# Winograd convolution on one core: transformed rows without gaps, read by each matmul as one run

## The chip, the cores and the metric

The kernel runs on one core of a Trainium2 chip. The metric is device time in microseconds (us) of one execution. The median of three executions of the kernel before is 1513.2 us (1512.68 to 1513.95).

## The reference

The input x has 32 images of 192 channels, each 56 by 56, in fp32. It is group-normalized (32 groups of 6 channels, eps 1e-5, no scale and no shift), convolved 3 by 3 with padding 1 to 192 channels, a bias is added, and x itself is added to the result:

```python
g = v.reshape(B_, G, C_ // G, H_, W_)
m = jnp.mean(g, axis=(2, 3, 4), keepdims=True)
s = jnp.var(g, axis=(2, 3, 4), keepdims=True)
gn = ((g - m) / jnp.sqrt(s + eps)).reshape(v.shape)

out = jnp.einsum('bkl,ok->bol', cols, weight) + bias[None, :, None]
x = x + out
```

`cols` are the 192 * 9 patches of the zero-padded normalized image.

## The kernel before

**What is computed.** The convolution uses a one-dimensional Winograd form, F(4,3), along the rows of the image: four output rows are made from six input rows. Six linear combinations of the input rows ("points", `POINTS`) are multiplied with six combinations of the weights and combined into four output rows. Along a row the convolution stays direct: three shifts `kx` of the same transformed row.

**Two images at a time.** There are 16 pairs of images. Channels 0 to 127 of the first image are unit A, those of the second unit B, and channels 128 to 191 of both together, 64 partitions each, are unit R. Each pair takes four steps j with `TILES = (4, 3, 4, 3)` tiles of four output rows, so a step makes 16 or 12 output rows of 56 columns. Steps are numbered k, 64 in all.

**A unit's way through the engines.** On DVE (vector engine), `differences` (L625), `quads` (L636) and `transform` (L648 to L656) make the six points of a unit in `v`, 24 or 18 rows of 56 fp32. ACT (scalar engine) writes `high` (L479), the fp16 rounding of `v` times the inverse deviation; DVE writes `low` (L664), the fp16 rest, to `va` for A and B and to `vr` for R. `va` and `vr` are laid out as [tile, point, 58 columns] in fp16: every row has a zero cell before and behind its 56 values, so rows of the same point in successive tiles are 6 * 58 cells apart. SP issues eight DMAs per step (`stack`, L265 to L268) that lay high and low parts of `vr` above each other in `st`, the operand of 128 rows for the 64 left-over channels.

**Products.** On PE (the matmul engine), `stage_of_products` (L337 to L364) runs for each step, for three stages and for A, B and R. A stage has two chains, one for each of two points s, and each chain adds up 14 matmuls in one PSUM bank: for each kx three with `va` (high weights and high data, low weights and high data, high weights and low data), in that order of kx, then three with `st` and `ur` (kx 0, 1, 2), one with `ul` (kx 2) and one with `us` (kx 0). The moving operand is

```python
return va[:, kp, i, part, 0:n, s, kx:kx + W]
```

that is n rows of 56 columns (n is 4 or 3), 224 or 168 columns, written to consecutive PSUM columns. For R each matmul is a pair, one for each image, on two halves of 64 output columns of the array. A step so has 3 * 3 * 28 = 252 matmuls in a row, a pair counted as one.

**Back.** ACT copies each finished pair of banks to `prod` (`copy_stage`, L491), DVE combines (`halve` L672, `rows` L687 to L690), adds bias and x (`add_x`, L698), and SP stores. While PE works on step k, DVE and ACT make the operands of step k+1 and finish step k-1.

**What sets the order.** The order of each engine's instructions is written out by hand in the `body` functions; engines meet by semaphores. PE waits before a stage 0 for `low_ready` and `stacked`, and before every stage for `copied` of the same unit's previous stage. Statistics of the next pair of images run on ACT in steps 1 and 2 of each pair (`sum_x`, `sum_squares`), with a few tiny matmuls on PE (L332).

Of the kernel before, what the change touches and what calls it, by code (L numbers as in the profile page):

```python
# [50 lines left out]
P = 128  # L51
IMAGES, CH, H, W = 32, 192, 56, 56
# [7 lines left out]
OUT = 4  # L60
POINTS = OUT + 2
TILES = (4, 3, 4, 3)
STEPS = len(TILES)
FIRST_ROW = [OUT * sum(TILES[:j]) for j in range(STEPS)]
MAXT = max(TILES)
WP = W + 2
assert OUT * sum(TILES) == H


SLOT = {1: 0, 3: 1, 2: 2, 4: 3, 0: 4, 5: 5}  # L70
# [23 lines left out]
def preact_conv(nc, x, w_cols, bias, matrices, identity, out):  # L94

    with ExitStack() as ctx:
        def sb(name, shape, dt=F32):
            return ctx.enter_context(nc.sbuf_tensor(name, shape, dt))

        def sem(name):  # L100
# [1 line left out]

        xt = sb("xt", [P, 2, 3, H + 2, W])

        diff = sb("diff", [P, MAXT, OUT, W])
        quad = sb("quad", [P, MAXT, 2, W])
        v = sb("v", [P, MAXT, POINTS, W])

        va = sb("va", [P, 2, 2, 2, MAXT, POINTS, WP], F16)
        vr = sb("vr", [P, 2, MAXT, POINTS, WP], F16)  # L110
        st = sb("st", [P, 2, 2, 2, MAXT, POINTS, WP], F16)

        prod = sb("prod", [P, 3, STAGES, CHAINS, MAXT * W])
        rest = sb("rest", [P, 3, CHAINS, MAXT * W])
# [51 lines left out]
        low_rest = st[:, 1].rearrange("p i a t s c -> p (i a t s c)")[:, 0:POINTS * PLANE]\  # L166
# [51 lines left out]
        def u_parts(c, stage):  # L218
# [5 lines left out]
            return (high_[:, slots].rearrange("p s k o -> p s (k o)"),  # L224
                    low_[:, slots].rearrange("p s k o -> p s (k o)"), planes, f)

        block = ctx.enter_context(nc.Block())


        @block.sync  # L230
        def _(sp):
# [23 lines left out]

            def stack(j, sp_):

                n = TILES[j] * POINTS * WP
                for i in (0, 1):
                    mine = slice(i * REST, (i + 1) * REST)  # L260
                    high = vr[mine, 0].rearrange("p t s c -> p (t s c)")
                    low = vr[mine, 1].rearrange("p t s c -> p (t s c)")
                    s1 = st[:, sp_, i, 0].rearrange("p t s c -> p (t s c)")
                    s2 = st[:, sp_, i, 1].rearrange("p t s c -> p (t s c)")
# [61 lines left out]
        def _(pe):  # L326
# [10 lines left out]
            def stage_of_products(stage, t, j):  # L337

                n, kp = TILES[j], j % 2
                images = (t,) if t != R else (0, 1)  # L340
                couts = slice(0, P) if t != R else slice(P, CH)
                for chain in range(CHAINS):
                    s = CHAINS * stage + chain

                    def parts(i, part, kx):
                        return va[:, kp, i, part, 0:n, s, kx:kx + W]

                    def stacks(i, which, kx):
                        return st[:, kp, i, which, 0:n, s, kx:kx + W]

                    terms = []
                    for kx in range(KX):
                        terms += [(ua[:, 0, s, kx, couts], parts, 0, kx),
                                  (ua[:, 1, s, kx, couts], parts, 0, kx),
                                  (ua[:, 0, s, kx, couts], parts, 1, kx)]
                    terms += [(ur[:, s, kx, couts], stacks, 0, kx) for kx in range(KX)]
                    terms += [(ul[:, s, couts], stacks, 0, KX - 1), (us[:, s, couts], stacks, 1, 0)]
                    for i_term, (lhs, tile_of, which, kx) in enumerate(terms):
                        for i in images:
                            at = slice(0, P) if t != R else slice(i * REST, (i + 1) * REST)  # L360
                            mm = nc.tensor.matmul(ps[at, CHAINS * t + chain, 0:n * W], lhs, tile_of(i, which, kx),  # L361
                                                  start=(stage == 0 and i_term == 0),
                                                  stop=(i_term == len(terms) - 1), skip_group_check=stage > 0)
                mm.then_inc(products, 1)  # L364
# [39 lines left out]
        def _(act):  # L404
# [69 lines left out]
            def high(k, t, par, j):  # L474

                n = TILES[j]
                act.wait_ge(v_ready, 3 * k + FORWARD[t] + 1)
                to = va[:, j % 2, t, 0, 0:n] if t != R else vr[:, 0, 0:n]
                nc.scalar.mul(to[:, :, :, 1:1 + W].rearrange("p t s c -> p (t s) c"),  # L479
                              v[:, 0:n].rearrange("p t s c -> p (t s) c"), rstd[:, par, t:t + 1])\  # L480
                  .then_inc(high_ready, 1)

            def copy_stage(stage, k, t, j):

                n, c = TILES[j] * W, t // 2
# [106 lines left out]
        def _(dve):  # L592
# [38 lines left out]

# [7 lines left out]
            def transform(k, t, par, j):  # L639
                n = TILES[j]  # L640
                dve.wait_ge(diffed, 3 * k + FORWARD[t] + 1)
                if t != R:
                    dve.wait_ge(low_ready[(R, A)[t]], k + 1)
                elif k:
                    dve.wait_ge(low_ready[B], k)
                d01 = diff[:, 0:n, 0:2].rearrange("p t i c -> p t (i c)")
                d23 = diff[:, 0:n, 2:4].rearrange("p t i c -> p t (i c)")
                nc.vector.scalar_tensor_tensor(v[:, 0:n, 4:6].rearrange("p t i c -> p t (i c)"), d01, -4.0, d23,  # L648
                                               ALU.mult, ALU.add)
                for i, sign in ((3, ALU.add), (4, ALU.subtract)):  # L650
                    nc.vector.scalar_tensor_tensor(v[:, 0:n, SLOT[i]], diff[:, 0:n, 1], 2.0, diff[:, 0:n, 2],  # L651
                                                   ALU.mult, sign)
                dve.wait_ge(quaded, 3 * k + FORWARD[t] + 1)
                nc.vector.scalar_tensor_tensor(v[:, 0:n, SLOT[1]], quad[:, 0:n, 1], mean6[:, par, t:t + 1],  # L654
                                               quad[:, 0:n, 0], ALU.add, ALU.add)
                nc.vector.tensor_tensor(v[:, 0:n, SLOT[2]], quad[:, 0:n, 1], quad[:, 0:n, 0], ALU.subtract)\  # L656
                  .then_inc(v_ready, 1)

            def low(k, t, par, j):
                n = TILES[j]  # L660
                dve.wait_ge(high_ready, 3 * k + FORWARD[t] + 1)
                src = va[:, j % 2, t] if t != R else vr
                view = lambda part_: src[:, part_, 0:n, :, 1:1 + W].rearrange("p t s c -> p (t s) c")
                nc.vector.scalar_tensor_tensor(view(1), v[:, 0:n].rearrange("p t s c -> p (t s) c"),  # L664
                                               rstd[:, par, t:t + 1], view(0), ALU.mult, ALU.subtract)\
                  .then_inc(low_ready[t], 1)
# [210 lines left out]
```

## Time and profile before

| | |
|---|---|
| median of three executions | 1513.2 us |
| profiled execution | 1511.88 us, of which its span is 1510.1 us |
| PE busy | 1448.2 us, 96% of the span |
| DVE busy | 1373.5 us, 91% |
| ACT busy | 915.5 us, 61% |
| POOL busy | 91.2 us, 6% |
| mean granted clock of PE | 0.998 of full speed |
| DMA moved | 239.31 MB |

The span runs from the first to the last instruction; the profiled execution's own time has 1.8 us more around it. The matmul records show when each matmul started; a matmul's recorded duration (some 260 ns) overlaps those of its neighbours, so the pace of PE is read from the distance of starts, not from durations.

### The profile page before, as it was taken

To read this page: it belongs to the slowest core of one execution; us is meant where nothing else is said; L and a number is where in the kernel's file an instruction comes from. 1 tells how busy PE (TensorE), PEld (TensorE's weight loads), DVE (VectorE), ACT (ScalarE), POOL (GpSimd) and SP (SyncE) were. 2 spreads that over 40 slices of the span, in tenths; PEclk is the share of its full clock that TensorE was granted. 3 is DMA by queue.
4 is the path that set the end of the run, shared out by engine and by line. 5 is a ranking of instruction groups with operands and counts; after the bars stand their busy time and mean duration, and the time that the engine had idled before them with its cause. 6 is when DMAs were issued, how large, how long until landed. Compare 5 with 4: busy or idle time off the path is not lost.

```text
span 1510.1 us, 50141 instructions
## 1 busy us (share of the span) xinstructions
PE 1448.2 (96%) x21648; PEld 1369.0 (91%) x21648; DVE 1373.5 (91%) x2804; ACT 915.5 (61%) x1538; POOL 91.2 (6%) x133
## 2 busy tenths in 40 slices
PE   1499999999999999999999999999999999999998
PEld 0399999999999999999999999999999999999997
DVE  7988989989898998989999898998989899898994
ACT  6275573846648475673947658485674947558332
POOL 1010010101001010010101001010000101001000
PEclk9999999999999999999999999999999999999999
DMA  6454738557385654738556374754728456474542
GB/s 183 125 146 120 224 106 231 133 160 204 78 239 132 187 153 129 228 89 239 144 162 183 93 229 127 206 147 133 229 71 259 132 163 173 116 217 117 132 111 87
DMA packets 85086, 239.31 MB, mean 158 GB/s; under 512 B 14720, under 2 KB 14848, under 8 KB 78720
## 3 DMA queue, kind: packets, MB, share of 16 engines
q1 hardware_dynamic: 84864, 236.10, 56.3%
q8 instruction: 169, 2.77, 0.8%
q14 instruction: 53, 0.43, 0.1%
HBM read 79.17 MB, written 77.07 MB: 103 GB/s over the span
## 4 chain that ended last, share of the span: by engine, by line
PE 83%; DVE 9%; ACT 3%; DMA 2%; issue 1%; SPq 1%; POOL 0%; ACTq 0%; DVEq 0%; POOLq 0%
PE ps L361 83%; DMA out<-xt 1%; DVE va L664 1%; DVE diff L625 1%; DVE xt L698 1%; ACT unread L426 1%; DVE v L651 1%; DVE vr L664 1%; DMA xt<-w_cols 1%; ACT va L479 0%; DVE v L654 0%; DVE rest L672 0%; DMA xt<-x 0%; DVE v L648 0%; ACT unread L410 0%
## 5 line engine op out<-in xcount | busy, mean ns | idle before, releaser
L361 PE MATMUL ps<-va,ua 128*128 128x224 f16 (+3 forms) x13824 | 1093.9, 249 | 19.9 <-DVE va L664 15.7
L361 PEld LDWEIGHTS ps<-va,ua 128*128 128x128 f16 (+1 forms) x13824 | 881.1, 102 | 89.3 <-issue 36.4
L491 ACT ACTIVATE prod<-ps,unscale 128x448 f32<-128x448 f32 (+1 forms) x576 | 325.5, 581 | 369.1 <-PE ps L361 365.2
L361 PE MATMUL ps<-st,ur 128*128 128x224 f16 (+3 forms) x4608 | 487.6, 248 | 0.0
L361 PEld LDWEIGHTS ps<-st,ur 128*128 128x128 f16 (+1 forms) x4608 | 312.8, 102 | 2.8
L361 PE MATMUL ps<-st,us 128*128 128x224 f16 (+3 forms) x1536 | 286.3, 247 | 0.0
L361 PE MATMUL ps<-st,ul 128*128 128x224 f16 (+3 forms) x1536 | 285.8, 247 | 0.0
L664 DVE SCALAR_TENSOR_TENSOR va<-v,rstd,va 128x1008 f16<-128x1008 f32 (+1 forms) x128 | 184.8, 1444 | 95.4 <-ACT va L479 95.2
L479 ACT ACTIVATE va<-v,rstd 128x1008 f16<-128x1008 f32 (+1 forms) x128 | 163.0, 1274 | 112.7 <-DVE v L656 112.6
L698 DVE SCALAR_TENSOR_TENSOR xt<-part,biases,xt 128x896 f32<-128x896 f32 (+1 forms) x192 | 197.4, 1028 | 0.1
L625 DVE TENSOR_TENSOR diff<-xt 128x896 f32<-128x896 f32 (+1 forms) x192 | 185.7, 967 | 0.2
L410 ACT ACTIVATE unread<-xt 128x3136 bf16<-128x3136 f32 x48 | 135.1, 2815 | 19.8 <-DMA xt<-x 19.5
L426 ACT ACTIVATE unread<-xt,neg_mean 128x3136 bf16<-128x3136 f32 x48 | 139.1, 2898 | 0.1
L479 ACT ACTIVATE vr<-v,rstd 128x1344 f16<-128x1344 f32 x64 | 81.7, 1276 | 78.3 <-DVE v L656 76.1
L651 DVE SCALAR_TENSOR_TENSOR v<-diff 128x168 f32<-128x168 f32 (+1 forms) x384 | 120.5, 355 | 0.0
L361 PEld LDWEIGHTS ps<-st,ul 128*128 128x128 f16 (+1 forms) x1536 | 116.2, 102 | 2.4
L672 DVE SCALAR_TENSOR_TENSOR rest<-prod 128x448 f32<-128x448 f32 (+1 forms) x192 | 102.4, 560 | 17.5 <-ACT prod L491 17.5
L361 PEld LDWEIGHTS ps<-st,us 128*128 128x128 f16 (+1 forms) x1536 | 116.4, 102 | 0.9
L648 DVE SCALAR_TENSOR_TENSOR v<-diff 128x448 f32<-128x448 f32 (+1 forms) x192 | 107.5, 560 | 0.0
L636 DVE SCALAR_TENSOR_TENSOR quad<-xt 128x448 f32<-128x448 f32 (+1 forms) x192 | 107.4, 560 | 0.0
L664 DVE SCALAR_TENSOR_TENSOR vr<-v,rstd,vr 128x1344 f16<-128x1344 f32 x64 | 92.2, 1440 | 3.7 <-ACT vr L479 3.7
L654 DVE SCALAR_TENSOR_TENSOR v<-quad,mean 128x224 f32<-128x224 f32 (+1 forms) x192 | 79.8, 416 | 0.0
(74 smaller groups left out, 638.1 us busy)
## 6 DMA issues: line engine op xcount, KB each, us to landing
xt<-x SPq DMA_DIRECT2D x32, 1232.0 KB, 8.9
st<-vr SPq DMA_DIRECT2D x192, 174.0 KB, 3.3
out<-xt SPq DMA_DIRECT2D x64, 448.0 KB, 4.9
st<-vr SPq DMA_DIRECT2D x192, 130.5 KB, 3.5
out<-xt SPq DMA_DIRECT2D x64, 336.0 KB, 4.3
xt<-x SPq DMA_DIRECT2D x32, 616.0 KB, 12.5
out<-xt SPq DMA_DIRECT2D x64, 224.0 KB, 3.0
st<-vr SPq DMA_DIRECT2D x64, 173.9 KB, 3.9
```

What stands on the lines that cost most here:

```text
L361: mm = nc.tensor.matmul(ps[at, CHAINS * t + chain, 0:n * W], lhs, tile_of(i, which, kx), start=(stage == 0 and i_term == 0), stop=(i_term ...
L410: nc.scalar.activation(unread[:], x_flat(par, t), ACT.Copy, accum_out=total[:, t:t + 1])\
L426: nc.scalar.activation(unread[:], x_flat(par, t), ACT.Square, bias=neg_mean[:, t:t + 1], accum_out=squares[:, t:t + 1]).then_inc(summed, 1)
L479: nc.scalar.mul(to[:, :, :, 1:1 + W].rearrange("p t s c -> p (t s) c"), v[:, 0:n].rearrange("p t s c -> p (t s) c"), rstd[:, par, t:t + 1])\
L491: nc.scalar.mul(prod[:, t, stage, :, 0:n], ps[:, CHAINS * t:CHAINS * (t + 1), 0:n], unscale[:, c:c + 1])\
L625: nc.vector.tensor_tensor(diff[:, 0:n].rearrange("p t i c -> p (t i c)"), g[:, 2:OUT * n + 2].rearrange("p h c -> p (h c)"), g[:, 0:OUT * ...
L636: nc.vector.scalar_tensor_tensor(quad[:, 0:n].rearrange("p t i c -> p t (i c)"), d12, -4.0, d34, ALU.mult, ALU.add).then_inc(quaded, 1)
L648: nc.vector.scalar_tensor_tensor(v[:, 0:n, 4:6].rearrange("p t i c -> p t (i c)"), d01, -4.0, d23, ALU.mult, ALU.add)
L651: nc.vector.scalar_tensor_tensor(v[:, 0:n, SLOT[i]], diff[:, 0:n, 1], 2.0, diff[:, 0:n, 2], ALU.mult, sign)
L664: nc.vector.scalar_tensor_tensor(view(1), v[:, 0:n].rearrange("p t s c -> p (t s) c"), rstd[:, par, t:t + 1], view(0), ALU.mult, ALU.subtr ...
L672: nc.vector.scalar_tensor_tensor(rest[:, t, :, 0:n], prod[:, t, 0, :, 0:n], 2.0, prod[:, t, 1, :, 0:n], ALU.mult, ALU.subtract).then_inc(h ...
L698: nc.vector.scalar_tensor_tensor(y, part[:, t % 2, 0:n].rearrange("p t i c -> p (t i c)"), biases[:, t // 2:t // 2 + 1], y, ALU.add, ALU.add)\
```

## The change

A transformed row now has 57 cells instead of 58: the zero cell behind a row is the zero cell ahead of the next. The order of the rows is turned: the point is outside and the tile inside, [point, tile, 57 columns], packed for the n tiles of the step, with one more zero at the end. The rows of one point thus lie next to each other, and a matmul reads them as one run of n * 57 - 1 columns, 227 or 170, starting at cell s * n * 57 + kx. Between two rows the run takes in one column that belongs to no output; it lands in PSUM and `copy_stage` skips it: it reads rows of 56 out of 57 columns. `v` and `diff` get the same order (point or row outside, tile inside), so four of DVE's operations of `transform` lose a dimension of their operands, and `differences` reads and writes rows of 56 in the new order. The number of instructions of each kind stays the same.

```diff
@@ -63,7 +63,9 @@
-WP = W + 2
+WP = W + 1
+
+CELLS = -(-(MAXT * POINTS * WP + 1) // 16) * 16
@@ -102,13 +104,13 @@
-        diff = sb("diff", [P, MAXT, OUT, W])
+        diff = sb("diff", [P, OUT * MAXT * W])
         quad = sb("quad", [P, MAXT, 2, W])
-        v = sb("v", [P, MAXT, POINTS, W])
-
-        va = sb("va", [P, 2, 2, 2, MAXT, POINTS, WP], F16)
-        vr = sb("vr", [P, 2, MAXT, POINTS, WP], F16)
-        st = sb("st", [P, 2, 2, 2, MAXT, POINTS, WP], F16)
+        v = sb("v", [P, POINTS * MAXT * W])
+
+        va = sb("va", [P, 2, 2, 2, CELLS], F16)
+        vr = sb("vr", [P, 2, CELLS], F16)
+        st = sb("st", [P, 2, 2, 2, CELLS], F16)
@@ -224,6 +226,10 @@
+        def planes_of(cells, n):
+
+            return cells[:, 0:POINTS * n * WP].rearrange("p (r c) -> p r c", c=WP)[:, :, 1:WP]
+
@@ -255,13 +261,13 @@
             def stack(j, sp_):
-                n = TILES[j] * POINTS * WP
+                n = TILES[j] * POINTS * WP + 1
...
@@ -343,10 +349,10 @@
                     def parts(i, part, kx):
-                        return va[:, kp, i, part, 0:n, s, kx:kx + W]
+                        return va[:, kp, i, part, s * n * WP + kx:(s + 1) * n * WP + kx - 1]
 
                     def stacks(i, which, kx):
-                        return st[:, kp, i, which, 0:n, s, kx:kx + W]
+                        return st[:, kp, i, which, s * n * WP + kx:(s + 1) * n * WP + kx - 1]
...
-                            mm = nc.tensor.matmul(ps[at, CHAINS * t + chain, 0:n * W], lhs, tile_of(i, which, kx),
+                            mm = nc.tensor.matmul(ps[at, CHAINS * t + chain, 0:n * WP - 1], lhs, tile_of(i, which, kx),
@@ -475,20 +481,21 @@
-                to = va[:, j % 2, t, 0, 0:n] if t != R else vr[:, 0, 0:n]
-                nc.scalar.mul(to[:, :, :, 1:1 + W].rearrange("p t s c -> p (t s) c"),
-                              v[:, 0:n].rearrange("p t s c -> p (t s) c"), rstd[:, par, t:t + 1])\
-                  .then_inc(high_ready, 1)
+                to = va[:, j % 2, t, 0] if t != R else vr[:, 0]
+                nc.scalar.mul(planes_of(to, n), v[:, 0:POINTS * n * W].rearrange("p (r c) -> p r c", c=W),
+                              rstd[:, par, t:t + 1]).then_inc(high_ready, 1)
...
-                nc.scalar.mul(prod[:, t, stage, :, 0:n], ps[:, CHAINS * t:CHAINS * (t + 1), 0:n], unscale[:, c:c + 1])\
+                sums = ps[:, CHAINS * t:CHAINS * (t + 1), 0:n * WP].rearrange("p b (t c) -> p b t c", c=WP)
+                nc.scalar.mul(prod[:, t, stage, :, 0:n * W].rearrange("p b (t c) -> p b t c", c=W),
+                              sums[:, :, :, 0:W], unscale[:, c:c + 1])\
                   .then_inc(copied[t], 1)
@@ -622,10 +629,9 @@
-                nc.vector.tensor_tensor(diff[:, 0:n].rearrange("p t i c -> p (t i c)"),
-                                        g[:, 2:OUT * n + 2].rearrange("p h c -> p (h c)"),
-                                        g[:, 0:OUT * n].rearrange("p h c -> p (h c)"), ALU.subtract)\
-                  .then_inc(diffed, 1)
+                by_row = lambda first: g[:, first:first + OUT * n].rearrange("p (t i) c -> p i t c", i=OUT)
+                nc.vector.tensor_tensor(diff[:, 0:OUT * n * W].rearrange("p (i t c) -> p i t c", i=OUT, c=W),
+                                        by_row(2), by_row(0), ALU.subtract).then_inc(diffed, 1)
@@ -643,27 +649,26 @@
-                nc.vector.scalar_tensor_tensor(v[:, 0:n, 4:6].rearrange("p t i c -> p t (i c)"), d01, -4.0, d23,
-                                               ALU.mult, ALU.add)
+                row = lambda i, count=1: diff[:, i * n * W:(i + count) * n * W]
+                slot = lambda at, count=1: v[:, at * n * W:(at + count) * n * W]
+                tiles = lambda plane: plane.rearrange("p (t c) -> p t c", c=W)
+                nc.vector.scalar_tensor_tensor(slot(4, 2), row(0, 2), -4.0, row(2, 2), ALU.mult, ALU.add)
...
@@ -701,9 +706,8 @@
-            for tile_ in (va[:].rearrange("p a b c t s w -> p (a b c t s) w"),
-                          vr[:].rearrange("p c t s w -> p (c t s) w")):
-                nc.vector.memset(tile_[:, :, 0:WP:WP - 1], 0.0).then_inc(cleared, 1)
+            for cells in (va[:].rearrange("p a b c n -> p (a b c) n"), vr[:]):
+                nc.vector.memset(cells[:, :, 0:MAXT * POINTS * WP + 1:WP], 0.0).then_inc(cleared, 1)
```

Left out are only the operands of the four copies in `stack` (the same ranges on the flat tiles), of the other `transform` operations (on `slot` and `row`), of `low` (on `planes_of`) and of `low_rest`.

## Rows read from the trace of the kernel before

**Rows 1.** The page's head: span and number of instructions.

```profile
span 1510.1 us, 50141 instructions
```

**Rows 2.** View of waits: engine, line, waited for, us in total, times, longest.

```profile
PE ps L361 <- DVE va L664: 15.7, 2, 13.5
...
PE ps L361 <- ACT prod L491: 4.1, 1, 4.1
```

**Rows 3.** By stretch (four steps): length, busy of PE, PEld, DVE, ACT, POOL; clock.

```profile
403.53:422.87 19.34, 19.34 (x338) 18.54 (x337) 19.34 (x36) 8.65 (x12) 0.00 (x0) 1.00 0.51 132
422.87:448.45 25.58, 25.58 (x338) 23.98 (x336) 23.95 (x56) 10.20 (x13) 0.00 (x0) 1.00 0.93 279
448.45:467.80 19.35, 19.35 (x338) 18.55 (x337) 19.16 (x34) 18.52 (x25) 4.53 (x4) 1.00 0.58 154
467.80:493.58 25.78, 25.78 (x346) 24.17 (x345) 21.10 (x51) 19.45 (x49) 1.09 (x4) 1.00 0.32 83
```

**Rows 4.** Timeline of PE, n = 4, unit B: start of first, us, xcount.

```profile
425.65 1.05 PE L361 MATMUL ps<-va,ua 128*128 128x224 f16 x9
...
425.94 0.47 PE L361 MATMUL ps<-va,ua 128*128 128x224 f16 x3
...
426.25 0.46 PE L361 MATMUL ps<-va,ua 128*128 128x224 f16 x3
...
426.55 0.46 PE L361 MATMUL ps<-st,ur 128*128 128x224 f16 x3
...
427.04 1.05 PE L361 MATMUL ps<-va,ua 128*128 128x224 f16 x9
...
427.34 0.47 PE L361 MATMUL ps<-va,ua 128*128 128x224 f16 x3
...
427.64 0.45 PE L361 MATMUL ps<-va,ua 128*128 128x224 f16 x3
...
427.93 0.46 PE L361 MATMUL ps<-st,ur 128*128 128x224 f16 x3
...
428.32 0.26 PE L361 MATMUL ps<-st,us 128*128 128x224 f16 x1
428.52 0.29 PE L361 MATMUL ps<-va,ua 128*64 128x224 f16 x2
```

**Rows 5.** Timeline of PE, n = 3, unit B.

```profile
450.54 0.83 PE L361 MATMUL ps<-va,ua 128*128 128x168 f16 x9
...
451.58 0.83 PE L361 MATMUL ps<-va,ua 128*128 128x168 f16 x9
...
452.54 0.24 PE L361 MATMUL ps<-st,us 128*128 128x168 f16 x1
452.70 0.26 PE L361 MATMUL ps<-va,ua 128*64 128x168 f16 x2
```

**Rows 6.** Groups of instructions, shapes apart: busy us, mean ns, idle before.

```profile
L491 ACT ACTIVATE prod<-ps,unscale 128x448 f32<-128x448 f32 x288 | 179.7, 630 | 262.5 <-PE ps L361 259.1
...
L625 DVE TENSOR_TENSOR diff<-xt 128x896 f32<-128x896 f32 x96 | 104.1, 1084 | 0.0
...
L625 DVE TENSOR_TENSOR diff<-xt 128x672 f32<-128x672 f32 x96 | 81.6, 850 | 0.2
...
L651 DVE SCALAR_TENSOR_TENSOR v<-diff 128x224 f32<-128x224 f32 x192 | 65.9, 384 | 0.0
...
L687 DVE SCALAR_TENSOR_TENSOR part<-rest,prod 128x224 f32<-128x224 f32 x96 | 36.9, 384 | 1.1 <-ACT prod L491 1.1
...
L719 DVE TENSOR_REDUCE column<-xt 128x192 f32<-128x1728 f32 x2 | 6.2, 3100 | 4.6 <-DMA xt<-w_cols 4.6
```

**Rows 7.** Timeline of DVE: the last operand of a step with n = 4.

```profile
421.39 1.62 DVE L664 SCALAR_TENSOR_TENSOR va<-v,rstd,va 128x1344 f16<-128x1344 f32 x1
```

**Rows 8.** DMA issues: size each, median us from issue to landing.

```profile
st<-vr SPq DMA_DIRECT2D x192, 174.0 KB, 3.3
```

**Rows 9.** Timeline of SP: the last stack DMA of the same step.

```profile
415.11 0.85 SPq L268 DMA_DIRECT2D st<-vr  x1
```

More of the change, by code:

```diff
@@ L164, in preact_conv @@
         u = [flat[:, at:at + 4 * PLANE].rearrange("p (s n) -> p s n", s=4) for at in (0, 4 * WIDE)]
-        low_rest = st[:, 1].rearrange("p i a t s c -> p (i a t s c)")[:, 0:POINTS * PLANE]\
+        low_rest = st[:, 1].rearrange("p i a c -> p (i a c)")[:, 0:POINTS * PLANE]\
             .rearrange("p (s k o) -> p s k o", s=POINTS, k=KX)
@@ L256, in stack @@
             def stack(j, sp_):
-                n = TILES[j] * POINTS * WP
+                n = TILES[j] * POINTS * WP + 1
                 for i in (0, 1):
                     mine = slice(i * REST, (i + 1) * REST)
[L261 to L264, printed above, removed]
+                    high = vr[mine, 0]
+                    low = vr[mine, 1]
+                    s1 = st[:, sp_, i, 0]
+                    s2 = st[:, sp_, i, 1]
                     sp.dma_start(s1[0:REST, 0:n], high[:, 0:n]).then_inc(stacked[sp_][i], 16)
@@ L477, in high @@
                 act.wait_ge(v_ready, 3 * k + FORWARD[t] + 1)
-                to = va[:, j % 2, t, 0, 0:n] if t != R else vr[:, 0, 0:n]
-                nc.scalar.mul(to[:, :, :, 1:1 + W].rearrange("p t s c -> p (t s) c"),
-                              v[:, 0:n].rearrange("p t s c -> p (t s) c"), rstd[:, par, t:t + 1])\
-                  .then_inc(high_ready, 1)
+                to = va[:, j % 2, t, 0] if t != R else vr[:, 0]
+                nc.scalar.mul(planes_of(to, n), v[:, 0:POINTS * n * W].rearrange("p (r c) -> p r c", c=W),
+                              rstd[:, par, t:t + 1]).then_inc(high_ready, 1)
             def copy_stage(stage, k, t, j):
-                n, c = TILES[j] * W, t // 2
+                n, c = TILES[j], t // 2
                 act.wait_ge(products, STEP_PRODUCTS * k + 3 * stage + t + 1)
@@ L645, in transform @@
                     dve.wait_ge(low_ready[B], k)
-                d01 = diff[:, 0:n, 0:2].rearrange("p t i c -> p t (i c)")
-                d23 = diff[:, 0:n, 2:4].rearrange("p t i c -> p t (i c)")
-                nc.vector.scalar_tensor_tensor(v[:, 0:n, 4:6].rearrange("p t i c -> p t (i c)"), d01, -4.0, d23,
-                                               ALU.mult, ALU.add)
+                row = lambda i, count=1: diff[:, i * n * W:(i + count) * n * W]
+                slot = lambda at, count=1: v[:, at * n * W:(at + count) * n * W]
+                tiles = lambda plane: plane.rearrange("p (t c) -> p t c", c=W)
+                nc.vector.scalar_tensor_tensor(slot(4, 2), row(0, 2), -4.0, row(2, 2), ALU.mult, ALU.add)
                 for i, sign in ((3, ALU.add), (4, ALU.subtract)):
-                    nc.vector.scalar_tensor_tensor(v[:, 0:n, SLOT[i]], diff[:, 0:n, 1], 2.0, diff[:, 0:n, 2],
-                                                   ALU.mult, sign)
+                    nc.vector.scalar_tensor_tensor(slot(SLOT[i]), row(1), 2.0, row(2), ALU.mult, sign)
                 dve.wait_ge(quaded, 3 * k + FORWARD[t] + 1)
-                nc.vector.scalar_tensor_tensor(v[:, 0:n, SLOT[1]], quad[:, 0:n, 1], mean6[:, par, t:t + 1],
+                nc.vector.scalar_tensor_tensor(tiles(slot(SLOT[1])), quad[:, 0:n, 1], mean6[:, par, t:t + 1],
                                                quad[:, 0:n, 0], ALU.add, ALU.add)
-                nc.vector.tensor_tensor(v[:, 0:n, SLOT[2]], quad[:, 0:n, 1], quad[:, 0:n, 0], ALU.subtract)\
+                nc.vector.tensor_tensor(tiles(slot(SLOT[2])), quad[:, 0:n, 1], quad[:, 0:n, 0], ALU.subtract)\
                   .then_inc(v_ready, 1)
@@ L662, in low @@
                 src = va[:, j % 2, t] if t != R else vr
[L663 to L666, printed above, removed]
+                nc.vector.scalar_tensor_tensor(planes_of(src[:, 1], n),
+                                               v[:, 0:POINTS * n * W].rearrange("p (r c) -> p r c", c=W),
+                                               rstd[:, par, t:t + 1], planes_of(src[:, 0], n),
+                                               ALU.mult, ALU.subtract).then_inc(low_ready[t], 1)
             def halve(k, t, j):
```

## The prediction

> **What bounds the kernel now.** The page's head gives the span [rows 1]. The view of waits comes next: it shows whether PE ever waits for the other engines. The reader is to see that in the whole span PE waited for an operand twice, 15.7 us together, and for a freed bank once, 4.1 us [rows 2]; all of that lies in the start of the kernel, so afterwards PE never stands. The table by stretch says the same of four steps in steady state, cut at the first matmul of each: PE is busy through all of 19.34, 25.58, 19.35 and 25.78 us, at a granted clock of 1.00, the level of 2.4 GHz, while DVE has 0.00, 1.63, 0.19 and 4.68 us left and ACT at least half of the steps without statistics [rows 3]. So PE's stream of matmuls is the bound, DVE stands close behind it, and what counts is how far apart two matmuls start.
>
> A step has 252 matmuls in a row (a pair of R counted once). Most follow each other at one pace; where B hands over to R, 0.20 us pass between two starts instead of 0.10 (428.32 to 428.52) and 0.16 instead of 0.07 at n = 3 [rows 4, 5]. I take the same for R to A, six such places a step, 0.10 and 0.09 us extra each. That leaves (25.58 - 0.6) / 252 = 99.1 ns a matmul at n = 4 and (19.35 - 0.54) / 252 = 74.7 ns at n = 3. Whole chains of 14 agree: 427.04 - 425.65 = 1.39 us, 99.3 ns each, and 451.58 - 450.54 = 1.04 us, 74.3 ns each [rows 4, 5]. At 2.4 GHz the columns alone are 224 / 2.4 = 93.3 and 168 / 2.4 = 70.0 ns. There are 5.8 and 4.7 ns above that, and the question is what they hang on.
>
> The narrow stretches of the timeline answer it. In a chain the first nine matmuls are three of kx 0, three of kx 1 and three of kx 2. At s = 0 these triples take 0.29, 0.31 and 0.30 us; at s = 1 they take 0.30, 0.30 and 0.29 us [rows 4]. Weights, banks and column counts are the same kind in all six, only the cell at which a row starts differs. A row begins at cell 58s + 348t + kx, which modulo 4 is 2s + kx for every tile: 0, 1, 2 at s = 0 and 2, 3, 0 at s = 1. The two short triples are those whose rows start on a multiple of 4 cells (8 bytes). That fits a reader that fetches words of 8 bytes, four columns: a row of 56 is 14 words when it starts on one and 15 when it does not, 60 words against 56 in a matmul of four rows, and 60 words at four columns each are 240 columns, 100.0 ns. Where it starts on a word the matmul runs near 0.29 / 3 = 97 ns or a little under (10 ns steps of the view), that is its columns and about 4 more.
>
> **The change part by part.**
>
> *Matmuls, more columns.* 227 for 224 and 170 for 168: taken alone, 3 / 2.4 = 1.25 ns and 0.83 ns more for each of 252 * 32 = 8064 matmuls of either kind, 8064 * 2.08 = 16.8 us longer, all of it on the path.
>
> *Matmuls, one run instead of four or three.* One run of 227 columns touches 57 words if it starts at 0 or 1 modulo 4 and 58 if at 2 or 3, so 228 or 232 columns' time; one of 170 touches 43 words, and 44 only from offset 3, so 172 or 176. Starts: s * 228 + kx at n = 4, thus kx itself; s * 171 + kx at n = 3, thus 3s + kx modulo 4, which is 3 in 19 of 84 matmuls of a step's six points. Two bounds. The best is the columns plus the 4 of an aligned matmul before: 231 and 174 columns, 96.25 and 72.5 ns. The worst is that one run still pays once what a row pays now when badly placed, four columns on top of that: 235 and 178, 97.9 and 74.2 ns. Nearest to the rows is the word count itself, never below columns plus 4: 231 to 232 at n = 4, so 96.7 ns, and 174 to 176 at n = 3, mean 174.5, so 72.7 ns. Savings: 99.1 - 96.7 = 2.4 ns and 74.7 - 72.7 = 2.0 ns, 8064 * 4.4 ns = 35.5 us, with the added columns already in it. With the bounds it is 8064 * (2.85 + 2.2) = 40.7 us and 8064 * (1.2 + 0.5) = 13.7 us.
>
> The row on this is the short triple at s = 0, kx 0, whose rows start in turn at 0 and 8 bytes modulo 16 and which costs nothing extra [rows 4]. [...]
>
> *copy_stage.* ACT reads 8 or 6 rows of 56 instead of two long runs, 576 times. Two runs of 224 take 630 ns [rows 6]. DVE's operations on rows of 56 with hops (L687 writes so) take 384 ns, as much as L651 on the same 224 elements in longer pieces [rows 6]; so I take 0. Upper bound: the reduce L719, which hops at each element, takes 3100 / 1728 = 1.79 ns an element, where L625 takes 1084 / 896 = 1.21, a ratio of 1.5; a copy would be 0.3 us longer, nine to a step 2.8 us, and ACT has 10.7, 15.4, 0.8 and 6.3 us idle in the four steps [rows 3], so only in the third would it run 2 us late, made good in the fourth. A copy's bank is wanted again two units later, 2 * 25.58 / 9 = 5.7 us, so even that costs PE nothing by itself. Lower bound: no cheaper than 630 ns, as the elements are as many.
>
> *differences, transform, low, high.* The same elements in rows of 56 or in longer runs: 0 by the same pair of rows. Below: nothing gained on elements; above: `differences` at 1.79 ns an element, 1604 - 1084 = 0.52 us and 1203 - 850 = 0.35 us more [rows 6]. That is 6 * 0.87 = 5.2 us in four steps. The cover is DVE's 6.5 us of idle time in these [rows 3], and the last operand of a step with n = 4, which ends at 421.39 + 1.62 = 423.01 and is wanted at 425.65, 2.6 us ahead [rows 4, 7]. PE's gain eats 252 * 2 * 4.4 ns = 2.2 us of the 6.5, so 4.3 us stay: what is late next is DVE, but not yet.
>
> *stack.* 2738 bytes a partition instead of 2784, a length no multiple of 4. Now 3.3 us from issue to landing [rows 8]. I take 0; above, doubled to 6.6 us, the last of a step's eight, issued at 415.11, would land at 421.7, still ahead of the step that starts at 422.87 and of unit B at 425.65 [rows 3, 4, 9]. Nothing to gain, since PE waits for none of them. The memset of zero cells and the packing of `va` cost nothing that can be seen.
>
> *Sum.* Profiled execution 1511.9 us, 1.8 of it around the span: 1511.9 - 35.5 = 1476.4. The median is 1.3 us above that execution, so 1478 us for the median.
>
> **The rivals.**
>
> *The misplacement costs the matmul, not the row.* The 0.30 and 0.31 us triples are then slow because their start is misplaced, be it one run or four; the merged run starts misplaced just as often (9 of 14 at n = 4, about 7 in 10 at n = 3) and only the columns are new: 16.8 us longer, 1530 us. It decides once less than a fifth of the 5.8 and 4.7 ns goes with the rows, as then the 1.25 and 0.83 ns weigh more. For it: the view's steps of 10 ns let no one see how the excess splits. Against it: the excess over the columns at n = 4 is larger than at n = 3, which a cost for each matmul would not give. [...]
>
> *Only part comes back.* Odd or unaligned ends of a run (227 is odd, 170 no multiple of 4) cost up to one more word on each matmul, the worst bound above: 13.7 us, 1499 us. For it: nothing in the trace has an odd column count. Against it: a misplaced row of 56 costs one word now, and a run has only one beginning.
>
> *DVE becomes the bound.* With hops at L719's price DVE has 83.55 + 5.2 = 88.8 us of work in four steps [rows 3], where PE would need 90.05 - 2.2 = 87.8; 1 us in four steps, 16 us over all, 1494 us. Against it: L687.
>
> *It does not move.* Stacks with odd lengths land late, or ACT's copies hold up `high`, and PE waits as long as it gains: 1513 us. Against it: 5.7 us of lead for the copies and 7 for the stacks.
>
> **How the numbers follow.** Forecast 0.64 (own range 1472 to 1490, from the two bounds and the rule in between); part comes back 0.11; DVE bound 0.05; no move 0.05; slower 0.15. The range reaches from below the best bound, 1468, to 1503, which takes in the part gain and DVE; it leaves out the slower case and no move. Faster by over 0.2% (3 us, about what a measurement of this kernel can tell): 0.64 + 0.11 + 0.05 = 0.80; within 0.2%: 0.05; slower 0.15.
>
> **What the profile after would show.** In the timeline, chains of 14 should take 1.35 us at n = 4 and 1.02 at n = 3, with triples of kx 0, 1 and 2 alike within 2 ns; by stretch, steps of 24.97 and 18.85 us. The first rival shows chains of 1.41 and 1.05 us with the triples still apart; the second 1.37 and 1.04. The copies at L491's successor should stay near 630 ns, `differences` near 1084. DVE bound would show as PE waits for `va` in the view of waits. The prediction is wrong if chains shrink and the time does not follow, or if the triples keep their differences.

## The result, and the profile after

The kernel after takes 1505.1 us (median of five executions, 1503.1 to 1507.5) against 1513.2; the ratio is 0.9949, 95% interval [0.9935, 0.9964]. It is 8 us faster, clear of the measurement's noise, but less than a quarter of the 35 us forecast, and the time lies above the forecast's range. In the profiled executions the span went from 1510.1 to 1501.3 us, 8.8 us.

The page's head after:

```profile
span 1501.3 us, 50141 instructions
```

The table by stretch after, one pair's four steps, columns as in [rows 3]:

```profile
401.13:420.43 19.30, 19.30 (x338) 18.49 (x337) 19.30 (x37) 8.66 (x12) 0.00 (x0) 1.00 0.50 129
420.43:445.78 25.35, 25.35 (x339) 24.15 (x337) 24.00 (x56) 10.31 (x13) 0.00 (x0) 1.00 0.94 282
445.78:465.08 19.30, 19.30 (x339) 18.49 (x337) 19.30 (x34) 18.45 (x26) 4.56 (x4) 1.00 0.59 154
465.08:490.62 25.54, 25.54 (x346) 24.32 (x345) 20.86 (x50) 19.31 (x47) 1.09 (x4) 1.00 0.32 83
```

PE is still busy through all of them at a granted clock of 1.00. A step with n = 4 is 0.23 us shorter than in [rows 3], one with n = 3 only 0.05 us: 32 * 0.28 = 9 us, the whole difference of the spans. In the view of waits PE's only wait that is not in the start is the one for the operands of the statistics matmuls, most of it in the start too (us in total, times, longest):

```profile
PE ps L338 <- POOLq L588: 22.8, 5, 15.3
```

So nothing was hidden and next to nothing new waits; the matmuls themselves came out slower than forecast. With the prediction's own 0.6 and 0.54 us a step for handovers they take (25.35 - 0.6) / 252 = 98.2 ns for 96.7 and (19.30 - 0.54) / 252 = 74.4 for 72.7. (The runs below put the handovers at 0.23 us a stage, 0.69 a step; with that it is 97.9 and 73.8 ns, and 98.8 and 74.0 before the change.)

The timeline of PE after, the unit that answers to [rows 4]:

```profile
423.18 1.04 PE L367 MATMUL ps<-va,ua 128*128 128x227 f16 x9
...
423.48 0.46 PE L367 MATMUL ps<-va,ua 128*128 128x227 f16 x3
...
423.77 0.46 PE L367 MATMUL ps<-va,ua 128*128 128x227 f16 x3
424.06 0.46 PE L367 MATMUL ps<-st,ur 128*128 128x227 f16 x3
...
424.55 1.05 PE L367 MATMUL ps<-va,ua 128*128 128x227 f16 x9
...
424.84 0.46 PE L367 MATMUL ps<-va,ua 128*128 128x227 f16 x3
...
425.14 0.46 PE L367 MATMUL ps<-va,ua 128*128 128x227 f16 x3
425.44 0.46 PE L367 MATMUL ps<-st,ur 128*128 128x227 f16 x3
```

The triples of kx 0, 1 and 2, which took 0.29, 0.31, 0.30 and 0.30, 0.30, 0.29 us, now take 0.30, 0.29, 0.29 and 0.29, 0.30, 0.30. The four dear triples got shorter by 0 to 2 hundredths of a us, the two cheap ones longer by 1; a chain of 14 takes 1.37 us for 1.39. Off PE, what was priced at nothing is nothing (groups of after, columns as in [rows 6]):

```profile
L497 ACT ACTIVATE prod<-ps,unscale 128x448 f32<-128x448 f32 x288 | 179.6, 630 | 251.9 <-PE ps L367 250.5
...
L633 DVE TENSOR_TENSOR diff<-xt 128x896 f32<-128x896 f32 x96 | 104.6, 1090 | 0.0
```

And the DMA issues of after, as [rows 8]:

```profile
st<-vr SPq DMA_DIRECT2D x192, 171.1 KB, 3.2
```

The copy out of rows of 57 in PSUM takes 630 ns as before, `differences` 1090 for 1084, and a stack lands in 3.2 us for 3.3.

### The profile page after: what moved, and what is told of

Its sections match the earlier page's. It is cut to its first block, busy times and chain, and to the rows that moved or that the text cites. A ratio compares the mean times of both kernels' runs of the same rounds, so it can differ in the third digit from the quotient of the medians.

```text
span 1501.3 us, 50141 instructions
## 1 busy us (share of the span) xinstructions
PE 1439.6 (96%) x21648; PEld 1372.5 (91%) x21648; DVE 1373.4 (91%) x2804; ACT 912.7 (61%) x1538; POOL 93.5 (6%) x133
## 4 chain that ended last, share of the span: by engine, by line
PE 83%; DVE 7%; ACT 4%; DMA 2%; issue 2%; SPq 1%; POOL 1%; ACTq 0%; DVEq 0%; POOLq 0%
PE ps L367 83%; ACT unread L432 1%; DVE va L668 1%; DMA xt<-x 1%; ACT unread L416 1%; DMA out<-xt 1%; DVE xt L703 1%; DVE diff L633 1%; DVE vr L668 1%; DVE v L657 1%; ACT va L485 0%; DVE rest L677 0%; DVE v L659 0%; DVE v L655 0%; ACT unsummed L439 0%
## 5 line engine op out<-in xcount | busy, mean ns | idle before, releaser
L367 PE MATMUL ps<-va,ua 128*128 128x227 f16 (+3 forms) x13824 | 1088.5, 250 | 18.2 <-DVE va L668 14.0
L367 PE MATMUL ps<-st,ur 128*128 128x227 f16 (+3 forms) x4608 | 486.5, 249 | 0.0
L367 PE MATMUL ps<-st,ul 128*128 128x227 f16 (+3 forms) x1536 | 288.7, 249 | 0.0
L367 PE MATMUL ps<-st,us 128*128 128x227 f16 (+3 forms) x1536 | 287.9, 249 | 0.0
```

Of the source, the lines that this page charges most:

```text
L367: mm = nc.tensor.matmul(ps[at, CHAINS * t + chain, 0:n * WP - 1], lhs, tile_of(i, which, kx), start=(stage == 0 and i_term == 0), stop=(i_ ...
```

## The experiments

My theory after the result: each 8-byte word that a run touches costs four columns' time, as the prediction said, but four more columns' time comes on top of the words, which the prediction left out. The rivals: eight columns' time for each line of 16 bytes that a run touches; a price for odd counts; or the single run is not what brought the gain at all.

### What one run costs

Four kernels keep all other work and change only which cells the matmuls read and how many columns they write. Within one step and stage all read the same place, so that a stage of 84 matmuls prices one pattern. Their products are not those of the convolution; only their time is used. In short:

```diff
+READ = {(0, 0): (1, 224, 224, 0), ...}   # (step, stage): rows, columns, pitch, first cell
 def parts(i, part, kx):
-    return va[:, kp, i, part, s * n * WP + kx:(s + 1) * n * WP + kx - 1]
+    return read(va[:, kp, i, part])
```

> The kernel after, with the operand read of the matmuls changed: within a step j and stage all matmuls read one run from the same cell 0, and only its length differs from stage to stage (224, 225, 226; 168, 170, 172; 227, 228, 232; 169, 171, 176 columns for the stages of steps 0, 1, 2, 3); the products are so those of other columns, and the copies read the first 224 or 168. Pace of a matmul = (stage length - 0.2 us) / 84. Theory 'whole words plus four' (a run costs four columns' time for each 8-byte word that it touches, and 4 columns on top): 224 at 95.0 ns, 225 to 228 all at 96.7, 232 at 98.3; 168 at 71.7, 169 to 172 all at 73.3, 176 at 75.0. Theory 'columns plus four': 95.0, 95.4, 95.8, 96.25, 96.7, 98.3 and 71.7, 72.1, 72.5, 72.9, 73.3, 75.0, a straight line. Theory 'odd or unaligned end costs': 225 and 227 dearer than 226 and 228 by 1 ns and more, 169 and 171 dearer than 170 and 172.

> As the run on the count, but with the lengths of the changed kernel, 227 in steps 0 and 2 and 170 in steps 1 and 3, and the first cell of the run differing from stage to stage: 1, 2, 3; 1, 2, 3; 4, 6, 7; 4, 6, 7. Theory 'whole 8-byte words plus four': 227 at 96.7 ns from cell 1 and 4, at 98.3 from 2, 3, 6 and 7; 170 at 73.3 from 1, 2, 4, 6 and at 75.0 from 3 and 7. Theory '16-byte lines' (eight columns' time for each line touched, and 2 to 4 on top): 227 at 97.5 from 1, 2, 3, 4 and at 100.8 from 6 and 7; 170 at 74 from all but 7, there 77. Theory 'the start doesn't matter, the odd count does': all 227 alike, all 170 alike.

> As the run on the count, but each matmul reads 4 rows (steps 0 and 2) or 3 rows (steps 1 and 3) of 56 columns as in the kernel before. Row pitch 348 cells from cell 0, 1, 2 in the stages of steps 0 and 1; pitch 344 from cell 0 and from cell 4, then pitch 57 from cell 0, in those of steps 2 and 3. Theory '8-byte words': pitch 348 from 0 at 95.0 ns, from 1 and 2 at 100 to 102; pitch 344 from 0 and from 4 both at 95.0; pitch 57, where three of four rows start off a word, near 99. For three rows 71.7, then 74 to 76, 71.7, 71.7, and near 73.5. Theory '16-byte lines': pitch 344 from 4 at 100 ns and 75, as each row touches eight lines instead of seven. Theory 'the start of the matmul counts, not that of each row': pitch 57 from 0 at 95.0 and 71.7.

> As the run on the count: one run of 224 columns (step 0), 168 (step 1), 228 (step 2), 172 (step 3), from cell 1, 2 and 4 in the three stages of each. Theory '8-byte words plus four': 224 at 96.7, 96.7, 95.0 ns; 168 at 73.3, 73.3, 71.7; 228 at 98.3, 98.3, 96.7; 172 at 75.0, 75.0, 73.3. Theory '16-byte lines': 224 (28 lines from cell 0) at 98 from all three cells, 168 at 75 from all three, 228 at 97.5 and 172 at 74. Theory 'only the count matters': each length at one pace, 95.0, 71.7, 96.7, 73.3.

Stages of the run on the count, by stretch: length, PE busy (x matmuls recorded), clock, DMA. In order 224, 225 and 226 columns; 168 and 170; 228.

```profile
509.27:517.54 8.27, 8.27 (x114) 1.00 1.04 365
517.54:525.89 8.35, 8.35 (x114) 1.00 1.00 218
525.89:534.24 8.35, 8.35 (x115) 1.00 0.85 277
534.24:540.55 6.31, 6.31 (x114) 1.00 0.00 0
540.55:546.94 6.39, 6.39 (x114) 1.00 0.83 194
...
561.92:570.45 8.53, 8.53 (x119) 1.00 0.73 202
```

The expectations took 0.2 us off a stage for its handovers; the starts themselves give 0.23, and 0.34 in the first two stages of step 2, which hold statistics matmuls too. The lines above have steps of 10 ns, so they give (8.27 - 0.23) / 84 = 95.7 ns for 224 columns and (8.35 - 0.23) / 84 = 96.7 for both 225 and 226. The trace has the starts to the nanosecond; the prices below are their median distance inside the chains of units A and B, over 14 of the 16 image pairs, and agree with the lines to 0.2 ns. By them 224 columns cost 95.8 ns, 225 and 226 cost 96.7, 227 and 228 cost 97.5, 168 cost 72.5, 169 and 170 cost 73.3.

From 168 to 224 columns the price grows by 95.8 - 72.5 = 23.3 ns, 2.40 columns a ns at the granted clock of 1.00. At this pace 95.8, 96.7, 97.5, 72.5 and 73.3 ns are 230, 232, 234, 174 and 176 columns: the number of cells rounded up to a pair, plus 6. It is neither four-cell words nor a straight line; and an odd count costs what the next even count costs, not 1 ns more than that. The 6 columns are 2.5 ns.

Stages of the run on offsets: 227 from cell 1 and from 2, 170 from 1 and from 2, then 227 from 6 (a stage with 0.34 off) and 170 from 7.

```profile
511.70:520.19 8.49, 8.49 (x115) 1.00 1.05 368
520.19:528.60 8.41, 8.41 (x114) 1.00 0.98 220
...
537.09:543.55 6.46, 6.46 (x115) 1.00 0.06 14
543.55:549.93 6.38, 6.38 (x114) 1.00 0.96 215
...
564.91:573.58 8.67, 8.67 (x118) 1.00 0.75 202
...
594.90:601.50 6.60, 6.60 (x114) 1.00 0.75 217
```

Of the run with even counts, 224 columns from cell 1 and from cell 2:

```profile
511.34:519.68 8.34, 8.34 (x114) 1.00 1.03 367
519.68:527.96 8.28, 8.28 (x114) 1.00 1.00 214
```

All prices of one run, in ns for a matmul, by the cell modulo 8 at which it starts:

| columns | 0 | 1 | 2 | 3 | 4 | 6 | 7 |
|---|---|---|---|---|---|---|---|
| 224 | 95.8 | 96.7 | 95.8 | | 95.8 | | |
| 227 | 97.5 | 98.3 | 97.5 | 98.3 | 97.5 | 99.3 | 99.3 |
| 228 | 97.5 | 98.3 | 97.5 | | 97.5 | | |
| 168 | 72.5 | 73.3 | 72.5 | | 72.5 | | |
| 170 | 73.3 | 74.2 | 73.3 | 74.2 | 73.3 | 73.3 | 75.9 |
| 172 | 74.2 | 75.0 | 74.2 | | 74.2 | | |

An odd start adds two columns' time, 0.8 ns (227 columns: 98.3 from cells 1 and 3, 97.5 from 0, 2 and 4). Late starts can cost more: 227 columns from cell 6 and 170 from cell 7 pay about four columns' time, 1.7 ns, above cells 2 and 1 (227 from cell 7 costs no more than from 6). Both touch one line of 16 bytes more than from cell 0, 30 instead of 29 and 23 instead of 22. But 224 columns from cells 2 and 4 touch one more too, 29 instead of 28, and 168 from there 22 instead of 21, at no cost. So the count of lines does not explain the late starts, and what does is open. The word of 8 bytes, which I took instead, shows nowhere in one run: 227 columns touch 58 words from 2 as from 6 and cost 97.5 and 99.3.

So 'only the count matters' misses by two columns at cell 1, and both others miss at cells 2 and 4 for 224 and 168 columns; '16-byte lines' came out right for 227 and 228 columns from these two cells.

Stages of the run on rows of 56, four rows: pitch 348 from 0, from 1, from 2 (the reads of the kernel before), and in the last line pitch 57 from 0.

```profile
512.08:520.35 8.27, 8.27 (x114) 1.00 1.01 356
520.35:529.13 8.78, 8.78 (x115) 1.00 1.02 213
529.13:537.76 8.63, 8.63 (x115) 1.00 0.82 261
...
574.68:583.08 8.40, 8.40 (x116) 1.00 0.14 35
```

Far rows cost 95.8, 101.8 and 100.0 ns by their start, as [rows 4] had let one see, and four rows from cell 0 cost just what one run of 224 does. The matmuls of [rows 4] that looked like 95 ns stand among dear ones: in the trace of before the next start comes 95 ns (median) behind each of the three of s = 0, kx 0 in unit B, but 103 behind the first of the dear triple after them. In a stage of its own such a matmul takes 95.8. Three rows: 72.5, 76.0, 74.3. Pitch 344 from 4, where every row touches one line more, gave 97.4, between what both theories said (95.0 and 100). And four rows at pitch 57 cost (8.40 - 0.23) / 84 = 97.3 ns by the line and 97.5 by the starts, what the run of 227 does, though three of them start off a word. The prediction had no place for that, and both theories that priced it missed (near 99, and 95.0).

### Is it the single run, or rows that lie near each other?

> As the run on the count, but 4 rows (steps 0 and 2) or 3 rows (steps 1 and 3) of 56 columns that lie next to each other: pitch 58 from cell 0, 1, 2 in the stages of steps 0 and 1; pitch 57 from 1, pitch 57 from 2 and pitch 64 from 1 in those of steps 2 and 3. The earlier runs gave 95.8 ns for 224 columns in one run as in rows, 97.5 for 227 columns and for 4 rows at pitch 57. Theory 'pairs of cells' (1 column's time for each cell of every 4-byte pair touched and 6 on top, as long as the next row is near): pitch 58 from 0, 1, 2 at 95.8, 99.2, 95.8 and 72.5, 75.0, 72.5 ns; pitch 57 at 97.5 from 1 and 2, and 74.2, 73.3; pitch 64 from 1 at 99.2 and 75.0. Theory '8-byte words for each row, wherever it lies' (what the prediction said): pitch 58 from 1 and 2 at 101.8 and 100.0 as in the far rows, 75.9 and 74.2 for three rows.

> As the run on the rows of 56, to tell whether rows that start off an 8-byte word are dear because of where they start or because the next row lies far away. Stages of step 0 (4 rows): pitch 60 from cell 2, pitch 346 from 2, pitch 346 from 0; of step 2: pitch 345 from 0, pitch 60 from 1, pitch 348 from 4; of step 1 (3 rows): 60 from 2, 346 from 2, 345 from 0; of step 3: 60 from 1, 346 from 1, 348 from 4. Modulo 8 cells pitch 60 has the starts of pitch 348, 346 those of 58 and 345 those of 57; the earlier runs gave 348 from 2 at 100.0 and from 1 at 101.8 ns, but 58 from 0 and 2 at 95.8, 58 from 1 at 99.2 and 57 from any cell at 97.5. Theory 'distance': pitch 60 from 2 at 95.8 ns and from 1 at 99.2, while 346 from 2 is at 98 to 100 and 345 at 99 or more. Theory 'start only': pitch 60 from 2 at 100.0 and from 1 at 101.8; 346 from 2 and 0 at 95.8; 345 at 97.5.

Stages of the run on near rows, four rows at pitch 58 from 0, 1 and 2:

```profile
509.91:518.19 8.28, 8.28 (x114) 1.00 1.03 363
518.19:526.75 8.56, 8.56 (x115) 1.00 1.00 204
526.75:535.02 8.27, 8.27 (x114) 1.00 0.87 283
```

95.8, 99.2 and 95.8 ns: from cell 2 near rows cost nothing extra. Pitch 57 from 1 and 2 gave 97.5, pitch 64 from 1 99.2; three rows at pitch 58 72.5, 75.0 and 72.5. The prices of 'pairs of cells' held throughout, for four rows and for three; those of '8-byte words', 100.0 and 101.8 at pitch 58, fell.

Stages of the run of near against far: pitch 60 from 2 (starts modulo 8 as pitch 348 from 2), pitch 346 from 2 and from 0 (as pitch 58), then pitch 345 from 0 (as pitch 57, 0.34 off).

```profile
511.38:519.66 8.28, 8.28 (x115) 1.00 1.04 361
519.66:528.14 8.48, 8.48 (x114) 1.00 0.99 200
528.14:536.61 8.47, 8.47 (x114) 1.00 0.83 261
...
556.18:564.77 8.59, 8.59 (x118) 1.00 0.06 21
```

In ns, by the starts, with the same first cell and the same starts modulo 8 in near and far:

| near | four rows | three rows | far | four rows | three rows |
|---|---|---|---|---|---|
| 60 from 2 | 95.8 | 72.5 | 348 from 2 | 100.0 | 74.3 |
| 58 from 2 | 95.8 | 72.5 | 346 from 2 | 98.3 | 75.0 |
| 58 from 0 | 95.8 | 72.5 | 346 from 0 | 98.2 | |
| 57 from 0 | 97.5 | 73.3 | 345 from 0 | 98.3 | 73.3 |

In all four with four rows far is dearer, so 'start only' falls; with three rows the last pair shows no difference. Far rows are not dear everywhere: pitch 348 from 0 and from 4, where every row starts on a word of four cells, cost 95.8, and pitch 346, where half the rows do, lies between that and 100.0. So start and distance act together: four rows that all start off a word of four cells cost 100.0 ns from cell 2 at pitch 348 and 95.8 from the same cell at pitch 60. Why the distance counts is not shown.

> The changed kernel with its storage kept (57 cells a row, point outside of tile) but each matmul reading 4 or 3 rows of 56 again, 224 or 168 columns, into consecutive PSUM columns, which the copies read as the kernel before did. It computes the whole result. Theory 'the gain came from rows lying next to each other, the single run adds nothing': at or a little under the changed kernel, 1499 to 1505 us, chains of 14 at 1.37 us. Theory of the prediction, 'the gain comes from reading one run': most of the gain goes back, 1510 to 1516 us, chains near 1.39.

```diff
 def parts(i, part, kx):
-    return va[:, kp, i, part, s * n * WP + kx:(s + 1) * n * WP + kx - 1]
+    return va[:, kp, i, part, s * n * WP + kx:(s + 1) * n * WP + kx]\
+        .rearrange("p (t c) -> p t c", c=WP)[:, :, 0:W]
```

With `copy_stage` of before. 1505.4 us (1503.5 to 1507.2), ratio 0.9951 [0.9937, 0.9964] against 0.9949 for the change. By stretch, a step with n = 4 and one with n = 3:

```profile
509.44:534.72 25.28, 25.28 (x338) 24.09 (x337) 23.98 (x56) 9.87 (x13) 0.00 (x0) 1.00 0.95 284
534.72:554.02 19.30, 19.30 (x338) 18.49 (x337) 19.02 (x33) 18.48 (x24) 4.52 (x4) 1.00 0.56 152
```

A step with n = 4 is 0.07 us shorter than that of the change, one with n = 3 exactly as long. The whole gain is there without the single run. It comes from the new order of storage.

### Versions that build on this

> The storage order of the change (point outside, tile inside) with the 58 cells a row of the kernel before, each matmul reading 4 or 3 rows of 56, 224 or 168 columns. It computes the whole result. Theory 'pairs of cells': kx 0 and 2 start on pairs in every row, 95.8 ns and 72.5; kx 1 touches a pair more in each row, 99.2 and 75.0; mean 96.8 and 73.2, some 16 us less than the changed kernel, 1489 us. Theory '8-byte words for each row': as the kernel before, 1513 us. Between them: if only kx 1 costs as much as in far rows (101.8 and 75.9), 1497 us.

```diff
-WP = W + 1
+WP = W + 2
-    return va[:, kp, i, part, s * n * WP + kx:(s + 1) * n * WP + kx - 1]
+    return va[:, kp, i, part].rearrange("p (r c) -> p r c", c=WP)[:, s * n:(s + 1) * n, kx:kx + W]
```

1498.7 us (1495.4 to 1499.8), ratio 0.9905 [0.9891, 0.9918]: better than both kernels by intervals that do not meet. By stretch, steps 0, 1 and 2:

```profile
508.49:533.56 25.07, 25.07 (x339) 23.95 (x337) 23.93 (x56) 8.93 (x13) 0.00 (x0) 1.00 0.95 275
533.56:552.98 19.42, 19.39 (x338) 18.39 (x337) 18.26 (x33) 18.60 (x24) 4.53 (x4) 1.00 0.60 159
552.98:579.28 26.30, 25.34 (x347) 24.14 (x345) 22.33 (x53) 20.53 (x49) 1.09 (x4) 1.00 0.33 89
```

Its view of waits, the line on the statistics matmuls:

```profile
PE ps L338 <- POOLq L587: 25.2, 10, 13.9
```

Step 0 is 0.51 us shorter than before, kx 0 and 2 at 95.8 ns and kx 1 at 99.2. Of the 16 us forecast over the change 6.4 came. One part was lost at n = 3, (19.21 - 0.69) / 252 = 73.5 ns a matmul for 73.2, 2 us over all; there the points start at different cells modulo 8 (0, 6, 4, 2), but whether that is the reason is not shown. The other is in step 2: PE now reaches its statistics matmuls before POOL has the operand and stands in the third stretch for 26.30 - 25.34 = 0.96 us. Between the last matmul before the second of these handovers and the first behind it a median pair has 0.56 us, 0.31 without a wait; and behind the start these waits come to 4.8 us over all, for 0.7 after the change. There PE waited 5 times in all, now 10. The two parts together do not make up the whole 9.6 us that are missing; the rest is open.

> The kernel with pitch 58 and rows of 56, and the second pair of statistics matmuls of each image pair put one unit later in PE's order (ahead of stage 2 of unit B instead of A). In the run with pitch 58 PE stood 0.56 us at that place instead of 0.2, in half of the image pairs, waiting for POOL. Theory 'PE is now held by the statistics there': 0.3 us for each of 15 pairs comes back, 1494 us against 1498.7. Theory 'what waits moves on': ACT gets the sums later, its copies and high of unit B come late, and the time is the same or worse, 1499 to 1505 us.

```diff
-if (j, stage, t) == (2, 2, A) and not last:
+if (j, stage, t) == (2, 2, B) and not last:
```

1524.0 us (1523.1 to 1526.2), ratio 1.0078 [1.0065, 1.0091]: slower than the kernel before, and far worse than even the rival said. Steps 2 and 3 by stretch:

```profile
562.34:587.86 25.52, 25.34 (x346) 24.13 (x345) 19.70 (x44) 20.43 (x49) 1.09 (x4) 1.00 0.34 92
587.86:608.83 20.97, 19.35 (x339) 18.45 (x337) 20.86 (x44) 8.26 (x12) 0.00 (x0) 1.00 0.42 114
```

From the timeline of DVE, late in step 2 of the pair before, with the idle time ahead of it:

```profile
493.89 1.27 DVE L667 SCALAR_TENSOR_TENSOR va<-v,rstd,va 128x1008 f16<-128x1008 f32 x1 [4.93 <-ACT va L485]
```

And from its view of waits:

```profile
PE ps L367 <- ACT prod L496: 31.4, 40, 4.2
```

Step 2 is better, step 3 takes 20.97 us for 19.21, with DVE busy through nearly all of it. At pitch 58 with the statistics in their old place the same operation of the same step stands in the timeline so:

```profile
573.64 1.27 DVE L667 SCALAR_TENSOR_TENSOR va<-v,rstd,va 128x1008 f16<-128x1008 f32 x1 [2.99 <-ACT va L485]
```

DVE's wait for ACT's `high` grew from 2.99 to 4.93 us, as ACT itself waits for the later sums (`unsummed`, L439): 35.9 us in 17 waits over all, where at pitch 58 it was 3.0 in one. What DVE could not do in step 2, where it is busy for 19.70 us instead of 22.33, falls into step 3, where it was already busy for 19.20 of 19.21 us at pitch 58: it has no idle time to catch up. ACT waits longer for DVE's `v` (191.5 us over all for the `high` of A and B, 121.5 at pitch 58), and PE for ACT's copies, 31.4 us in 40 waits where at pitch 58 it was 4.5 us in 2. [Rows 3] show that step with DVE at 19.34 of 19.34 us.

> As the kernel with pitch 58 and rows of 56, with a pitch of 64 cells, so that each row of a step with 3 tiles too starts at the same place of a 16-byte line (with pitch 58 the points of such a step start at 0, 6, 4, 2 modulo 8 and its matmuls take 73.6 ns instead of 73.2 as worked out). It computes the whole result; a stack transfer has 3072 bytes a partition instead of 2784. Theory 'lines': n = 3 at 73.2 ns, n = 4 unchanged at 96.9, 3 us less than with pitch 58, 1495.5 us. Rival: pitch 64 puts each row into a new line, kx 2 then touches eight lines a row, and n = 4 goes to 97.5 ns or more, 1501 us.

This is the kernel with pitch 58, with `WP = W + 8` and the cells behind a row cleared too. 1504.1 us (1502.1 to 1504.9), ratio 0.9939 [0.9926, 0.9953]. By stretch, steps 0, 1 and 2:

```profile
510.71:535.93 25.22, 25.22 (x338) 23.86 (x337) 23.77 (x56) 9.78 (x13) 0.00 (x0) 1.00 0.92 285
535.93:555.14 19.21, 19.21 (x338) 18.42 (x337) 18.69 (x34) 18.40 (x24) 4.54 (x4) 1.00 0.62 165
555.14:581.06 25.92, 25.50 (x347) 24.07 (x345) 21.90 (x52) 20.14 (x49) 1.09 (x4) 1.00 0.33 88
```

The rival was near on n = 4: (25.22 - 0.69) / 252 = 97.3 ns, kx 2 being at about 98 in its chains instead of 95.8. So rows 64 cells apart are not as good as rows 58 apart (25.22 us a step for 25.07), though they too lie near each other. At n = 3 nothing came: 19.21 us, 73.5 ns, as at pitch 58, not 73.2. PE stands 0.42 us in step 2 here as well.

## Why the prediction was wrong

**The bound** was right: PE's stream before and after, and the spans differ by what its steps do. That PE never stands after the start was not quite so. The view of waits before has one more line, which the prediction passed over:

```profile
PE ps L332 <- POOLq L581: 20.9, 3, 13.9
```

Two of these three waits lie in the start, and the third is 0.4 us, so this cost the forecast nothing; its place is the one that came to matter at pitch 58.

**Added columns** were right in kind. Their price is by pairs of cells: 224 to 227 costs four columns' time (95.8 to 97.5 ns), not three; 168 to 170 two (72.5 to 73.3). The forecast's 2.4 columns a ns is what the runs show: 168 and 224 columns in one run cost 72.5 and 95.8 ns.

**One run instead of rows** is the step that failed, twice. First its size. The forecast priced the merged run at 96.7 and 72.7 ns and built its floor, columns plus 4, on matmuls that take 95 ns among slower ones; alone they take 95.8, six columns above the count. To that come two columns for an odd start and four for some late ones, while the forecast priced 8-byte words, which show nowhere in a run. With the prices of the runs, the matmuls before come to (5 * 95.8 + 5 * 100.0 + 4 * 101.8) / 14 = 99.0 and (5 * 72.5 + 5 * 74.3 + 4 * 76.0) / 14 = 74.1 ns; those after, over all points and kx, to 98.0 and 73.9 ns. (Starts that no run priced are taken as the nearest that one did.) 8064 * (1.0 + 0.2) = 10 us, against 35.5 forecast and 8.8 measured. Most of it was lost at n = 3: 2.0 ns forecast, 0.2 by these prices. The rule in between, which the forecast names for its own range of 1472 to 1490, is shown by no run; what the runs show in its place is 97.5 ns for 227 columns from cells 0, 2 and 4, 98.3 from 1 and 3, 99.3 from 6 and 7, and 73.3 to 75.9 for 170. At n = 3 the forecast also began too high, at 74.7 ns before the change, since it took 0.54 us a step for handovers that measure 0.69; its own chain, 74.3, was nearer. At n = 4 its words, 231 to 232 columns, would average 96.4 ns and not the 96.7 it summed with, a slip the other way.

Second its cause. The misplaced triples of [rows 4] were dear because each of their rows starts off a word of four cells and lies 348 cells from the last (from cell 2 100.0 ns, against 95.8 at pitch 60); the forecast named the first condition alone. Rows at a pitch of 57 have the second gone and cost what one run costs, 97.5 ns from cell 0, so reading one run was not what brought the gain: the kernel with the new storage and rows of 56 takes 1505.4 us for 1505.1.

**Copies, transform, stack** at zero were right.

**The rivals.** 'Only part comes back' was nearest, 1499 us, with an odd count as its mechanism; an odd count costs one column (225 cost 96.7 ns as 226 do), so it was near by size and only partly by cause. 'The misplacement costs the matmul, not the row' fell: the misplaced starts of a run cost 2 to 4 columns (227: 98.3 and 99.3 ns for 97.5) where those of far rows cost 10 to 14 (100.0 and 101.8 for 95.8). DVE as the bound and 'it does not move' fell here; DVE does stand close, as the later statistics showed. The upper end of the range, 1503, was set with too much trust in a reading of steps of 10 ns.

## What to carry to other kernels

Price a matmul by a stage of equal ones, not by a cheap one between dear ones: here the cheap one showed 95 ns and takes 95.8. Store rows that one matmul reads next to each other and start them on even cells; at pitch 58 reading them as rows then cost what one run of as many columns costs (95.8 ns for 224), without the extra columns between rows. Try the pitch out: at 64 cells part of that was gone (97.3 ns a matmul at n = 4 for 96.7). And before moving a small operation out of a saturated engine's way, follow who gets its result: with a second engine full in the next step (DVE, 19.20 of 19.21 us), a delay by one unit, 2.8 us, cost 25 us over 16 pairs, where it was to remove some 5 us of waiting in all.

## What the runs showed of the hardware that was not expected

In these kernels a moving operand in fp16 that is one run from an even cell costs one column's time for each cell, rounded up to pairs, plus 6 columns, at 2.40 columns a ns (168: 72.5 ns, 224: 95.8 ns, 225 and 226: 96.7, 227 and 228: 97.5). An odd first cell adds two columns (227 from cell 1: 98.3), and a late one can add some four (227 from cell 6: 99.3 against 97.5; 170 from cell 7: 75.9 against 74.2 from cell 1). Four rows of 56 from cell 2 cost 95.8 ns at pitch 58, 98.3 at 346, 100.0 at 348. ACT's read of PSUM rows with a gap of one column after each 56 takes the same 630 ns as without gaps.
